# Hybrid scan, experts and attention block: every expert output weighed by ScalarE

## The diff under test

ScalarE weighs all four outputs of each group. Output 0 is now weighed by ScalarE in slots A0 and B2 too. Output 1 is weighed right before output 2, after the first of the slot's two decays; output 3 after the second decay, before the next slot. A ScalarE weighing is four ACTIVATE instructions of 128x128, one per token block with the gate as its scale; the VectorE one was a single 128x512 multiply. As ScalarE now reads all gates, VectorE waits, before it writes new gates in route_top, until the last weighing with the old ones is done.

```diff
-        DVE_FIRST = ("A0", "B2")
...
@@ ScalarE, step
-                    if silus and experts and slot not in DVE_FIRST:
+                    if silus and experts:
                         weigh_expert(i, f, g, 0)
...
-                    if not silus and experts and slot not in DVE_FIRST:
+                    if not silus and experts:
                         weigh_expert(i, f, g, 0)
...
                             if experts:
+                                weigh_expert(i, f, g, 1)
                                 weigh_expert(i, f, g, 2)
...
+                    if experts:
+                        weigh_expert(i, f, g, 3)
                     if slot == "B1" and p:
@@ VectorE, route_top
+                if has(i, 3 if f else 2):
+                    dve.wait_ge(ffn_free[2], group_use(i if f else i - 1, f, GROUPS - 1) * 4 + (11 // 3 + 2))
@@ VectorE
-            def weigh_expert(i, f, g, v):
-                G = group_use(i, f, g)
-                u = GE * FC + v
-                r = half(g // 2)
-                e = g % 2 * GE + v
-                dve.wait_ge(xr_added, G * GE + (v + 1))
-                dve.wait_ge(ffn_full[u % 3], G * 4 + (u // 3 + 1))
-                nc.vector.tensor_tensor(wout_tmp[v % 2][:, :, :], ffn_bank[u % 3][:, :].rearrange("p (b c) -> p b c", c=C),
-                                        wt[f][:, r, e:e + 1].to_broadcast([P, QB, C]), ALU.mult).then_inc(ffn_free[u % 3], 1)
@@ VectorE, step
                     state(times_b, n1)
-                    if experts and slot in DVE_FIRST:
-                        weigh_expert(i, f, g, 0)
...
                     state(scan, n1)
...
-                    if experts:
-                        weigh_expert(i, f, g, 1)
...
                     state(times_c, n1)
...
-                    if experts:
-                        weigh_expert(i, f, g, 3)
```

## What the kernel has to compute

```python
x = x + mamba(layernorm(x), ...)     # per state n: h = exp(delta*A[n])*h + delta*B[n]*xs ; y += C[n]*h
x = x + ffn(layernorm(x), router_w, w1, w2)
x = x + attention(layernorm(x), Wqkv, temp, Wout, bout)
x = x + ffn(layernorm(x), router_w, w1, w2)

def ffn(x, router_w, w1, w2):
    logits = tokens @ router_w.T
    topk_vals, topk_idx = jax.lax.top_k(logits, 2)
    weights = softmax(topk_vals)
    h = gelu(einsum('td,edf->etf', tokens, w1))
    out_all = einsum('etf,efd->etd', h, w2)
    output = sum(weights[:, :, None] * gathered, axis=1)
```

## Where the time went without the edit

| | |
|---|---|
| time, median of 3 | 2172.33 us (2172.07 to 2176.18) |
| the profiled execution | 2171.26 us, span 2169.5 us, granted TensorE clock 0.869 |
| TensorE (PE) busy | 1716.5 us, 79% |
| VectorE (DVE) busy | 1810.1 us, 83% |
| ScalarE (ACT) busy | 1148.7 us, 53% |
| GpSimd (POOL) busy | 682.2 us, 31% |

### One profiled run, no edit

The page is one execution under the profiler, slowest core; times in us unless marked ns, Lnnn a source line. Parts: engine busy times, 40 slices in busy tenths (PEclk is TensorE's granted clock), DMA queues, the critical chain, the costliest instruction groups (busy, mean ns, idle before and its releaser), DMA issues. The chain is left out here.

```text
span 2169.5 us, 22245 instructions
## 1 busy us (share of the span) xinstructions
PE 1716.5 (79%) x7218; PEld 1022.5 (47%) x7218; DVE 1810.1 (83%) x2391; ACT 1148.7 (53%) x1741; POOL 682.2 (31%) x445
## 2 busy tenths in 40 slices
PE   5465378847978987689876988679877888899988
PEld 2121134522535544455453655355444555576666
DVE  2799999999989899898899989998998999834341
ACT  2533336633645555555654546455555554566655
POOL 0001302720344323433334323443234433233233
PEclk9585568957978998889987999889998998999999
DMA  2254354444333432343342433234323443400000
GB/s 80 49 116 97 79 106 85 100 87 92 66 66 79 86 69 59 69 88 73 73 88 45 94 77 64 63 68 88 69 59 73 90 82 74 89 12 11 1 11 10
DMA packets 46820, 151.01 MB, mean 70 GB/s; under 512 B 3133, under 2 KB 29808, under 8 KB 30320
## 3 DMA queue, kind: packets, MB, share of 16 engines
q0 software_dynamic: 18432, 134.23, 30.7%
q1 hardware_dynamic: 28272, 15.34, 2.5%
HBM read 11.14 MB, written 4.19 MB: 7 GB/s over the span
## 5 line engine op out<-in xcount | busy, mean ns | idle before, releaser
L826 DVE TENSOR_TENSOR_SCAN hs<-dA,hs 128x1024 f32<-128x1024 f32 x256 | 650.3, 2581 | 5.8
L1170 PE MATMUL ffn_bank<-fnT,w1s 128*128 128x512 f32 x1024 | 543.0, 657 | 73.3 <-ACT hid L581 69.2
L1182 PE MATMUL ffn_bank<-w2s,hid 128*128 128x128 f32 x4096 | 545.4, 291 | 0.0
L1182 PEld LDWEIGHTS ffn_bank<-w2s,hid 128*128 128x128 f32 x4096 | 507.4, 203 | 56.3 <-issue 56.3
L446 POOL TENSOR_TENSOR xr<-xr,wout_tmp 128x512 f32<-128x512 f32 x240 | 361.8, 1507 | 498.8 <-DVE wout_tmp L903 284.4
L1134 PE MATMUL bc_bank<-bcs,sel 64*128 64x512 f32 x512 | 283.9, 563 | 283.8 <-DVE hs L837 245.8
L581 ACT ACTIVATE hid<-ffn_bank 128x512 f32<-128x512 f32 x512 | 299.4, 597 | 224.8 <-PE ffn_bank L1170 222.9
L418 POOL DMA_DIRECT2D ypost<-hs x128 | 112.0, 875 | 874.7 <-DVE hs L837 850.8
L1134 PEld LDWEIGHTS bc_bank<-bcs,sel 64*128 64x128 f32 x512 | 105.6, 210 | 543.2 <-DVE hs L837 292.9
L1170 PEld LDWEIGHTS ffn_bank<-fnT,w1s 128*128 128x128 f32 x1024 | 185.5, 201 | 288.6 <-issue 184.1
L816 DVE TENSOR_TENSOR hs<-du,bc_bank 128x1024 f32<-128x1024 f32 x256 | 300.7, 1214 | 12.0 <-PE bc_bank L1134 8.8
(11 more groups left out here) (150 smaller groups left out, 1391.8 us busy)
## 6 DMA issues: line engine op xcount, KB each, us to landing
ypost<-hs POOLq DMA_DIRECT2D x128, 1024.0 KB, 7.0
xt<-in_x SPq DMA_DIRECT2D x8, 512.0 KB, 4.1
xh<-in_x SPq DMA_DIRECT2D x8, 512.0 KB, 4.9
out<-xr SPq DMA_DIRECT2D x8, 512.0 KB, 3.2
w1s<-in_w SPq DMA_DIRECT2D x1, 1024.0 KB, 6.1
dA<-in_in_w SPq DMA_DIRECT2D x1, 256.0 KB
dA<-in_out_w SPq DMA_DIRECT2D x1, 128.0 KB
dA<-in_Wqkv SPq DMA_DIRECT2D x1, 64.0 KB
```

Of the source, the lines that this page charges most:

```text
L826: last = nc.vector.tensor_tensor_scan(h[:, dh, :], dA[(n + q) % 3][:, dh, :], h[:, dh, :], 0.0, ALU.mult, ALU.add)
L1170: nc.tensor.matmul(ffn_bank[u % 3][:, :], w1s[:, e, fc * P:(fc + 1) * P], fnT[f][:, th * BANK:(th + 1) * BANK], start=True, stop=True).the ...
L1182: last = nc.tensor.matmul(ffn_bank[u % 3][:, tb * C:(tb + 1) * C], hid[:, v, fc, tb * P:(tb + 1) * P], w2s[:, e, fc, :], start=(fc == 0), ...
```

## Forecast, written ahead of the run

The prediction took VectorE to bound the kernel while scans run and TensorE after 1900 us. Its terms, -43 - 5 + 25 + 9 = -14 us, gave 2158 us, range 2112 to 2196.

## Timing with the edit

Change in run time: +0.53%.

The changed kernel takes 2185.26 us (median of 4 runs, 2182.05 to 2188.91) against 2173.47 us for the kernel before, measured beside it: 1.0053 times as long, 95% interval 1.0033 to 1.0074. The forecast was 2158 us and faster.

A forecast was written before the change was run, and what follows sets the result against it.

The forecast's parts named there:

- VectorE's freed busy time: While scans run: 105 weighings before 1890 us leave VectorE, 72 us of its busy time; 60% counted as gain, -43 us.
- its freed waits: While scans run: VectorE's 38 us idle before weighings mostly return as waits for the broadcast banks; only -5 us counted.
- late GELU in the tail: Tail, 16 groups: table load waits for the last expert output and fourth weighing, 1.56 us later each, +25 us.
- the same in the scans' part: Some 6 of the 48 earlier groups, in slots bound by TensorE, have the same late table load, +9 us.
- I count 60% of the 72 us, -43, and -5 of the 38 us idle: While scans run: freed VectorE time counts only partly, as TensorE is 80% busy and coupled to VectorE through three banks.
- The strongest rival: All 64 groups: late GELU delays TensorE and the broadcasts, 100 us against 48 saved, about 2224 us; slower had chance 0.3.
- ScalarE has room on average: Whole kernel: ScalarE takes on 144 weighings of 1.14 us, about 164 us in all, which it can fit on average.

## Review

### Why the prediction was wrong

The forecast was 2158 us, 14 us faster; measured were 12 us slower, though 2185.26 lies in the range of 2112 to 2196. The forecast had four terms: -43 us for VectorE's freed busy time, -5 for its freed waits, +25 for a late GELU in the tail, +9 for the same in the scans' part. In the profiles the scans' part came out at +1 us where these terms give -39, and the tail at +10 where they give +25.

**Main cause of the outcome.** Nothing was gained while scans ran, so the loss in the tail stood alone. There no scan runs and TensorE is the bound. The weighing of output 3 now stands on ScalarE in front of the table load and the first GELU of the next group. The tail grew from 275.2 to 284.8 us, TensorE's waits there for GELU from 8.3 to 21.9 us, at the same granted clock (0.98). With output 3 alone returned to VectorE in the tail, the tail was 275.2 us again and the kernel took 2169.52 us, 0.21% less than before the change.

**The step that failed: "I count 60% of the 72 us, -43, and -5 of the 38 us idle".** This step turned most of VectorE's freed time into gain. VectorE was the busiest engine while scans run, and it was relieved of 105 weighings of 0.684 us. But the end of the scans' part did not move: 1894.3 us before, 1895.4 after, and with the tail weighed as before the kernel took 0.9995 times the old time. The whole of the -48 us failed to appear, and even with the forecast's own +9 us for a late GELU set against it, -39 were due. Two things took it:

- *GpSimd's adds met the scans.* Not thought of in the forecast. While VectorE weighed output 1, that weighing stood between a scan and a multiplication that reads PSUM, and so also set when GpSimd's add began. Now that ScalarE releases the add, 29 of 48 such adds overlap a scan, none of 47 did. VectorE's operations beside expert adds ran some 121 us over their usual time, 83 before. With adds on 4 of 128 channels, most of the sum left out, the change moved the end of the scans' part 15.7 us earlier instead of 1.1 later, so about 17 us went this way (an estimate: small adds also free their buffers sooner). The Trainium skill, page "SBUF — State Buffer", section "Who interferes with whom", says that a VectorE instruction with two SBUF inputs contends with a GpSimd instruction that reads SBUF, and one with at most one SBUF input, outside the two-port performance modes, does not. The traces agree: a scan reads dA and hs from SBUF and two of them took 5.51 us beside an add that itself took 3.52 us; the multiplication has one operand in PSUM, and the add beside it took 1.27 us. In the kernel before, the 143 such multiplications beside an expert add took 1.20 to 1.22 us, as the others did, while scans beside one took 2.26 to 3.31 us.
- *The waits moved to other instructions.* Waits for the broadcasts rose from 9.8 to 38.4 us in the scans' part, the one for the router's logits from 5.6 to 31.8, and 9.5 us for the heads' exponential came new, behind the fourth weighing. With small adds the waits for the broadcasts rose from 22.8 to 86.0 us. The forecast had said that waits for the broadcasts return, but only for the freed idle time, and kept 60% of the busy time as gain. That TensorE, 80% busy, delivers late in single slots was the part that it weighed too lightly: during the 38.4 us of waits for broadcasts TensorE stood idle for 0.1 us and worked 17.4 us on the convolution of the next sequence. No run moved that work, so how much each piece of it costs stays open.

**The late GELU.** Its mechanism was right, its size too large: 16 groups of the tail were to lose 1.56 us each, 25 us. The GELU did come 1.7 us later (0.98 to 2.69 us behind the last expert output in the median group), but the tail lost 9.6 us and the groups bound by TensorE alone 0.9 us each (14.0 to 14.9). TensorE fills three banks before it needs the first GELU, and in most groups of the tail it had not waited for one before the change (4 waits, 14 after); this slack can hide the rest of the delay. The +9 us for groups in the scans' part can't be told apart from the gain that was missing there; TensorE's waits for GELU fell in that part from 60.9 to 44.6 us, while 19.0 us of waits for ScalarE to empty a bank came, 0.9 before.

**The strongest rival**, 100 us lost by a late GELU in all 64 groups, did not happen. The GELU was later in the scans' part too, by 1.0 us in the median group (3.81 to 4.86), but TensorE did not wait for it longer there.

**That ScalarE has room on average** was true (60% busy after) and beside the point: it works in order. With output 3 back on VectorE in all groups and output 1 still on ScalarE, the kernel took 2199.80 us, since output 1 stood behind activations, a table load and a decay, and VectorE waited 68.3 us for the buffer that outputs 1 and 3 share.

### What to carry to other kernels

Work taken off the busiest engine is worth what the trace lets it be at each place, not its busy time: look at what the engine waits for next, and price that first. An instruction also times what it releases; before moving it, see which instruction of another engine starts behind it and what that would then run beside. A delay counts only beyond the slack that the waiting engine has: price it by the waits that the trace shows before the change. And weigh a move stage by stage: here it changed nothing measurable while scans ran, and lost 10 us where ScalarE's table load and GELU lead the next group.

### What the runs showed of the hardware that I had not expected

- GpSimd's adds weigh far more than its share of the span suggests. With the adds on 4 of 128 channels the kernel before fell from 2174.17 to 2094.21 us and its scans from 650.3 to 615.6 us, though GpSimd was 31% busy and never the bound. That kernel also shortens the adds themselves, so the 80 us need not be contention alone.
- The loss can fall on either side: in one overlap an add took 3.52 us in place of 1.27, with the two scans beside it 5.51 in place of 4.52.
- A wait added to GpSimd, which kept its add off the scans, made a kernel 7.5 us faster (2199.80 to 2192.34 us).
